# Zero matmuls among the v matmuls of a gated recurrence's prologue, instead of ahead of its projection

**Profiler page.** The page is one execution under the profiler, slowest core; times in us unless marked ns, Lnnn a source line. Parts: engine busy times, 40 slices in busy tenths (PEclk is TensorE's granted clock), DMA queues, the critical chain, the costliest instruction groups (busy, mean ns, idle before and its releaser), DMA issues.

```text
span 160.7 us, 7080 instructions; the slowest of 8 cores (157.4 to 160.7 us)
## 1 busy us (share of the span) xinstructions
PE 149.5 (93%) x2965; PEld 120.1 (75%) x2965; DVE 121.4 (76%) x804; ACT 53.0 (33%) x274; POOL 4.0 (2%) x7
## 2 busy tenths in 40 slices
PE   8649999999999999999999999999999999999993
PEld 2349998887788788878787877877787676767662
DVE  0623748888787888888887888887878878787874
ACT  3024445222332552233234543323222332332231
POOL 2007000000000000000000000000000000000000
PEclk9975599999999999999999999999999999999999
DMA  4796000000000010000000100000000100000100
GB/s 152 163 312 223 3 4 2 4 6 0 4 4 2 4 69 0 4 6 0 4 4 0 69 6 2 4 4 0 6 4 0 69 4 0 6 4 0 53 4 16
DMA packets 2911, 4.92 MB, mean 31 GB/s; under 512 B 704, under 2 KB 832, under 8 KB 2880
## 3 DMA queue, kind: packets, MB, share of 16 engines
q1 hardware_dynamic: 2880, 4.48, 9.2%
HBM read 3.43 MB, written 1.05 MB: 28 GB/s over the span
## 4 chain that ended last, share of the span: by engine, by line
PE 85%; DMA 5%; DVE 3%; issue 2%; ACT 2%; SPq 1%; DVEq 0%
PE pre L268 50%; PE pre L290 17%; PE pre L260 12%; DMA c_raw<-c 5%; PE pre L299 3%; PE hh_ps L307 2%; DVE frames L529 2%; ACT r_ps L440 2%; PE r_ps L307 1%; SPq L224 1%; SPq L225 0%; DVE frames L554 0%; DVE q L535 0%; ACT hh_ps L449 0%; DVE y_sb L540 0%
## 5 line engine op out<-in xcount | busy, mean ns | idle before, releaser
L268 PE MATMUL pre<-frames,u_hi 128*128 128x48 f16 x1500 | 88.1, 185 | 4.2 <-DVE frames L529 2.4
L268 PEld LDWEIGHTS pre<-frames,u_hi 128*128 128x128 f16 x1500 | 60.9, 96 | 22.4 <-DVE frames L529 7.0
L268 PE MATMUL pre<-frames,u_lo 128*128 128x48 f16 x756 | 49.6, 184 | 0.0
L268 PEld LDWEIGHTS pre<-frames,u_lo 128*128 128x128 f16 x756 | 32.0, 96 | 3.7
L440 ACT ACTIVATE r_ps<-pre 128x32 f32<-128x32 f32 x63 | 11.5, 183 | 51.3 <-PE pre L260 51.3
L449 ACT ACTIVATE hh_ps<-pre 128x32 f32<-128x32 f32 x64 | 11.7, 183 | 30.4 <-PE pre L260 28.6
L529 DVE TENSOR_TENSOR frames<-r_ps,h_all 128x32 f16<-128x32 f32 x63 | 12.1, 192 | 9.7 <-ACT r_ps L440 8.6
L535 DVE SCALAR_TENSOR_TENSOR frames<-z,hh_ps 128x32 f16<-128x32 f32 x63 | 11.8, 188 | 9.9 <-ACT hh_ps L449 2.6
L443 ACT ACTIVATE z<-pre 128x32 f32<-128x32 f32 x64 | 12.7, 198 | 11.7 <-PE pre L268 9.8
L260 PE MATMUL pre<-rh_lo,u_hi 128*128 128x16 f16 x252 | 16.2, 173 | 0.0
L260 PE MATMUL pre<-q_lo,u_hi 128*128 128x16 f16 x256 | 15.8, 170 | 0.0
(11 more groups left out here) (49 smaller groups left out, 144.6 us busy)
## 6 DMA issues: line engine op xcount, KB each, us to landing
x_sb<-x_t SPq DMA_DIRECT2D x4, 256.0 KB, 8.4
u_raw<-u SPq DMA_DIRECT2D x3, 256.0 KB, 3.3
c_raw<-c SPq DMA_DIRECT2D x3, 256.0 KB, 7.7
w_raw<-w SPq DMA_DIRECT2D x3, 256.0 KB, 8.8
out<-y_sb SPq DMA_DIRECT2D x3, 256.0 KB, 2.1
out<-y_sb SPq DMA_DIRECT2D x1, 192.0 KB, 1.9
out<-y_sb SPq DMA_DIRECT2D x1, 48.0 KB, 1.5
small_sb<-small SPq DMA_DIRECT2D x1, 19.0 KB, 6.8
```

The costliest lines, as they stand in the source:

```text
L268: mm = nc.tensor.matmul(out_wide, weights[:, g, k, m * P:(m + 1) * P], framed[name][:, k, part], start=False, stop=False, skip_group_check ...
```

**Starting point.**

| What | Value |
|---|---|
| Time, median of 3 runs | 161.41 us (161.21 to 162.03) |
| The profiled execution's own time | 162.44 us |
| Its span on the slowest core (core 7) | 160.7 us |
| Spans of the eight cores | 157.4 to 160.7 us |
| Mean granted TensorE clock of the cores | 0.964 to 0.975 |
| PE busy, share of the span | 149.5 us, 93% |
| DVE busy | 121.4 us, 76% |
| Zero matmuls (line 299) | 29, 12.2 us busy |
| Granted clock of core 7 from 12 to 20 us | 0.50 |
| Granted clock of core 7 from 22 us on | 1.00 |

**Task.**

```python
vz, vr, vh = cond @ C_z + b_z, cond @ C_r + b_r, cond @ C + b
xz, xr, xh = x @ W_z, x @ W_r, x @ W            # for all steps at once
def step(h, t):
    z = sigmoid(xz[t] + h @ U_z + vz)
    r = sigmoid(xr[t] + h @ U_r + vr)
    hh = tanh(xh[t] + (r * h) @ U + vh)
    return (1 - z) * h + z * hh
# h starts at zero; out[:, t] = x[:, t] + h after step t
```

**Change tried.** The constants become 7 and 0, so seven zero matmuls follow the bound's matmuls (ahead of the wait for the small load and v), and none stands directly ahead of the projection. Inside `times_c` each gate gets three: one after the first half of its matmuls, two after its last. Before, one stood between the gates H and R and two ahead of the projection. In all there are 16 instead of 3 behind the bound. A zero matmul has 512 columns of float16 and writes bank `MARKED_LAST`.

```diff
-MARKING, WARM_BOUND, WARM_V, WARM_XW = 8, 4, 1, 2
+MARKING, WARM_BOUND, WARM_V, WARM_XW = 8, 4, 7, 0
...
                         mm = nc.tensor.matmul(v_ps[g][:, m], c_raw[:, g, k, m * P:(m + 1) * P], cond_t[:, k],
                                               start=(g != H and m + k == 0), stop=(k == NC - 1),
                                               skip_group_check=True)
+                    if m == 0:
+                        zeros(MARKED_LAST)
                 mm.then_inc(v_summed, 1)
+                for _ in range(2):
+                    zeros(MARKED_LAST)
...
             nc.tensor.matmul(bound_ps, ones[:], u_max[:], start=False, stop=True).then_inc(bound_ready, 1)
+            for _ in range(WARM_V):
+                zeros(MARKED_LAST)
             pe.wait_ge(small_loaded, 16)
             times_c(Z)
             times_c(H)
-            for _ in range(WARM_V):
-                zeros(MARKED_LAST)
```

**Estimate beforehand.** TensorE's prologue holds the slowest core: v 2.8, nine zeros 1.9 and projection 4.3 us end at 19.3, not 22.6 us, 3.3 us sooner; less 0.4 us leaves 2.9 us, so 158.5 us, range 157.6 to 163.0 us.

**After the run.** Run time went up by 1.6%.

The change took the kernel from 161.35 us (161.21 to 162.03, 4 runs) to 164.24 us (163.05 to 164.71, 4 runs): a ratio of 1.0159 with a 95% interval of 1.0098 to 1.022. It is slower, by 1.6%, and the time lies above the forecast range; whether the loss reaches 2% the interval leaves open.

What follows compares the result with a forecast made beforehand.

Steps and rivals of the forecast that it cites:

- the step: TensorE's prologue, before the 10.28 us weight load: seven zeros, about 1.5 us, fill the wait hidden; the clock then holds through v.
- the hole behind the seven zeros: TensorE before v: the seven zeros end near 8.8 us, leaving 1.5 us idle before the late load.
- the 0.4 us: Taken off the 3.3 us gain for inputs that come late and cores where the clock dips; 2.9 us is left.
- The mechanism on a warm core: If the clock holds, v costs 2.8 us, nine zeros 1.9, the projection 4.3: it ends at 19.3, not 22.6 us.
- The rival: One core's clock still falls before v; six more zeros at 0.43 us, one given back: near 163.2 us; slower 0.32.
- The prediction's way to the other side: Slowest core after 1.5 us idle: cold clock, six more zeros on its path, ending near 163.2 us; chance of slower 0.32.

**Why the prediction was wrong.**

It foresaw 158.5 us from a clock that holds through v on the slowest core, 157.6 to 163.0 us as the range, and a chance of 0.32 for slower. The kernel took 164.24 us.

- **Cause of the loss.** On the slowest core of the profiled execution TensorE was at half clock when the v matmuls began, and there the added zeros cost time. TensorE waits for the third U maximum between the bound's two matmuls (1.93 us on that core, up to 2.28 us on others), and the change's seven zeros stand behind that wait. They ran while the clock fell, 2.44 us instead of 1.55, and v with nine zeros took 7.84 us, where v with three took about 6.4 us at half clock in the kernel before. That core's span was 162.4 us; a core that held its clock took 155.7 us. With ten more zeros ahead of the wait, and nothing taken out, the kernel took 158.89 us, all 32 cores between 155.6 and 157.2 us; with the ten behind it, 162.47 us; with the seven themselves moved ahead of it, 160.55 us (161.02 us over all runs), against 164.24 us for the change. So the cause is where the zeros stand, and not that they are executed.
- **Where the step failed.** The prediction said that the zeros fill the wait for the C load, took that the clock then holds as the likeliest case, and took off 0.4 us for late inputs and for cores where it dips. It looked for the hole behind the seven zeros, at 8.8 to 10.3 us, and passed over the one ahead of them. It took its chain from one core, on which that wait is 0.65 us. On four of the eight cores of the same profile it is 1.94 to 2.47 us, and their clock is at 0.50 to 0.66 from 8 to 10 us already. Core 2 and core 4 of the kernel before:

```profile
8.29 0.39 PE L322 MATMUL r_ps<-u_max,ones 128*128 128x3 f32 x2 [2.47 <-DVE u_max L478]
7.21 0.39 PE L322 MATMUL r_ps<-u_max,ones 128*128 128x3 f32 x2 [1.95 <-DVE u_max L478]
```

In place of the 0.4 us, a cold core of the change ended 6.7 us behind a warm one, and each of four executions had at least one core at 161 us or more. A mean loss was the wrong form for this; what counts is the chance that all eight hold.
- **The mechanism on a warm core was right, and its gain too small by 1.6 us.** The prediction let the projection end at 19.3 us. On the fastest core of the change it ended at 17.7 us. Of the 1.6 us, 1.1 us are luck of that core: v began at 9.2 us there, not 10.3, as its C load wasn't late. The rest is v with nine zeros, 4.1 us and not 4.7: the v matmuls were priced at 0.118 us each and took 0.09 us (0.35 us for four) between the zeros. That core took 155.7 us, where no core of the profile before was below 157.4.
- **The rival was the right one, and its price was off.** The prediction's way to the other side, a cold core that pays six more zeros at 0.43 us and gets one back, gave 163.2 us; its own terms, five zeros on top of 161.4 us, come to 163.6 us. The cold core of the profile paid less for the nine: 7.84 us at half clock against 6.36 us for v with three on the slowest core before, 1.5 us apart and not 2.6. But it got nothing back from an earlier return of the clock, as the granted clock stayed at 0.50 from 10 to 22 us. And the seven zeros weren't hidden: they ended at 10.55 us and not near 8.8, so v began 1.27 us later than on a core before with the same wait, and the projection took 0.78 us more.
- **What each half does.** The seven zeros alone gave 161.92 us, the nine alone 162.87 us, the kernel before 161.6 us beside them. The nine hold a clock that is full when v begins, and cost 1.5 us where it isn't; the seven, behind the hole, leave it full on some cores and not on all. With the hole filled, the nine are worth about 1 us (158.89 us with them, 159.95 us with the old three): without them five of eight cores lost the clock at the end of v although TensorE had waited for nothing.

The page "TensorE: Matmul & The Clock Gate" of the Trainium skill says in its section "What's actually happening" that "the default state is throttled, and activity releases the throttle". The traces agree in part: ten zeros ahead of the wait kept the clock at 1.00 on all eight cores, and on two cores of the change the clock came back behind the row of seven. But another core, busy without a gap from 8 us on, stayed at 0.50 from 10 to 22 us, so being busy did not bring the release by itself.

What stays open: the share of the second kind of hole, the wait for the third C load. In the profile of the change one core idled 1.54 us there, fell to a clock of 0.61 in the stretch from 12 to 14 us and took 159.5 us. It wasn't the slowest there, and the kernel with ten more zeros removes that wait too, as v begins later. With the seven zeros moved ahead of the first wait, though, the slowest core of the profiled execution (159.9 us) lost its clock in just this wait, 1.95 us long. So in that execution the second hole set the time once the first was filled. In the three other executions of the change only spans and clocks are known, so which hole felled their slowest cores can't be read.

**What to carry to other kernels.**

Filler that is to hold TensorE's clock belongs ahead of the first wait it must bridge; behind the wait it can run at half clock itself (here 2.44 us instead of 1.55) and puts the real work back. Price filler twice, for a core that holds the clock and for one that doesn't, and where the slowest of eight cores sets the time, ask how likely it is that all eight hold it. A view of all cores' spans and clocks shows this at once, when the slowest core alone shows only loss.

**What the runs showed of the hardware.**

- Busy time didn't tell whether the clock would hold or return. On the cold core of the change TensorE was busy without a gap (2.00 of 2.00 us in each stretch from 8 us on), first the seven zeros, then v matmuls and zeros in turn, and the clock stayed at 0.50 until the projection had run for some microseconds. On two other cores the clock was at 1.00 again from 12 us on, at the latest 1.0 us after the row of seven and before v was over. With the hole filled and the old three zeros, the clock of five cores fell at the end of v with TensorE never waiting (on one of them 1.97 of 2.00 us busy in the stretch in which it fell).
- The same hole had different ends: waits of 1.93, 1.92, 2.27 and 2.28 us on four cores of one execution all cost the clock, but two of these cores had it back by 12 us and two only at about 20 and 22 us. Their spans were 162.4, 161.3, 158.3 and 157.7 us.
- Zeros between float32 v matmuls cost less than their own time. At half clock v with nine zeros took 1.5 us more than v with three, 0.25 us for each zero and not 0.43. In the chain the eight v records of a gate took 1.34 us (twice 0.67) beside the zero between their halves, while eight in a row took 1.52 us in the kernel before, and sixteen 3.56 us.
- A zero matmul of 512 columns took 0.43 us at half clock and 0.22 us at full clock in the chain. The section "Wait — 56ns, not 53.3ns?" of "TensorE: Matmul & The Clock Gate" in the Trainium skill gives 426.7 and 215.7 ns from one start to the next for 512 columns; the trace agrees.
